# VectorE's order of work in a windowed attention: where the maxima are merged and where the heads are scaled

## The chip, the cores and the metric

The kernel runs on one core of a Trainium2 chip. The metric is the device time of one execution in microseconds (us); lower is better. PE, DVE, ACT, POOL and SP in the rows are TensorE, VectorE, ScalarE, GpSimd and SyncE.

## The reference

The reference is a small model of two layers, each a cross-attention and a mixture of experts, on x of shape (16, 256, 128) with a context of (16, 1601, 128). Only the first attention matters here. Its heads have 8 features, 16 of them:

```
q = heads(layernorm(x) @ Wq.T + bq);  k, v = heads(ctx @ Wk.T + bk), heads(ctx @ Wv.T + bv)
scores = where(mask == 0, -1e12, einsum('bhsd,bhtd->bhst', q, k) / sqrt(8))
x = x + (softmax(scores) @ v) @ Wp.T + bp
```

The mask is one for all batches. It leaves few keys, so the kernel works on windows of 512 keys and skips a window in which no query keeps a key; in this run one window of each batch is worked on. The layer's experts, the second attention and its experts follow, and the change touches none of them.

## The kernel before, in words

`l0_attention` (from L402) works through the live windows in a loop of two rounds, eight windows written out in each, on all five engines at once; semaphores order them. A window has 16 heads in four quads of four, and 256 queries in two tiles, so a quad has eight score tiles of 128 queries by 512 keys. A window's program is 16 steps (`STEPS_B`), four for each quad, with two score tiles in each. Each engine has its own list of what it does at step g, and it works through that list in order; where a wait holds it, everything behind stays.

The softmax takes two passes over the scores. In the first, TensorE computes a score tile into one of two PSUM buffers (`one_score`, L617), and VectorE takes its masked row maximum into one column of m_win (`reduce_one`, L938; the trace shows it as a custom instruction and an accumulator read). `one_score` waits until the reduction two scores before it is done, because there are only two buffers. In the text "score j" and "reduction j" are the j-th of the eight of a quad; a step holds an even and an odd one.

When all eight are reduced, `raise_max` (L951 to L960) merges the quad's maxima with those of earlier windows of the batch and splits the negative maximum into three bf16 parts, neg_m. It is five small operations, each waiting for the one before, and each needs the last reduction's result. It signals m_ready. TensorE waits for that in `turn_max` (L628), one step into the next quad, between its even score and the shifted scores: it turns the parts into rows, ScalarE moves them beside the queries (L824), and in the second pass TensorE computes the scores with the maximum taken off (`shifted_scores`, L637 and L641), ScalarE exponentiates them (L830), and TensorE multiplies by the values (`values`, L650). The second pass runs six to eight steps behind the first. TensorE's order in a step is even score, turn (steps 1, 5, 9 and 13), shifted scores, odd score, values, and then one of the smaller jobs: the context's turn and the keys' and values' projections of the next window (L600, L605, L610), the turn of outputs (L662), and at steps 14 and 15 of a window that finishes a batch the turn of the heads and their projection (L670, L677).

GpSimd takes the difference of old and new maxima and keeps the new ones (`keep_max`, L552 to L556, behind m_ready); ScalarE turns the difference into the factor alpha (L818). VectorE also rescales and adds outputs (L973, L981), takes the keys' remainders (L910, L915), and, for the batch that the window before completed, inverts the sums (`invert_sums`, L988 and L990), scales the heads by them (`give_heads`, L1003) and adds the projection to x (`add_to_x`, L1019). The last three stand in conditional blocks (`dve.If(finish != 0)`), since the first window has no finished batch behind it; 15 windows take them.

SyncE's queue loads for the next window: k_parts is stored, then, once step 5's values have freed the buffers (half_free), k_st and q_st are loaded, and then the next context.

VectorE's order before: at the last step of each quad it reduces both scores and then merges the quad's maxima; only then does it reduce the next quad's first score. At step 12, behind the second reduction, it inverts the sums and scales the heads in one block.

Of the kernel before, what the change touches and what calls it, by code (L numbers as in the profile page):

```python
# [22 lines left out]
KT = W // P  # L23
# [373 lines left out]
STEPS_B = QUADS * KT  # L397
# [4 lines left out]
def l0_attention(nc, x_sb, xlnT, spare, mask_bf, maskT, flags, ident, ident_bf, ctx, w, bias_row, q_parts, k_parts,  # L402
# [5 lines left out]
    with ExitStack() as st:  # L408
# [485 lines left out]
        def _(dve):  # L894
# [13 lines left out]
            def take_high(win):  # L908
                dve.wait_ge(sem["k_high"], ONE + win + 1)
                dve.scalar_tensor_tensor(key_rest[:], ps_m[:], bk, key_parts[:, 0, :], ALU.add,  # L910
                                         ALU.subtract).then_inc(sem["k_rest"], 1)

            def take_mid(win):
                dve.wait_ge(sem["k_mid"], ONE + win + 1)
                dve.tensor_tensor(key_parts[:, 2, :], key_rest[:], key_parts[:, 1, :],  # L915
                                  ALU.subtract).then_inc(sem["k_split"], 1)
# [18 lines left out]
            def reduce_one(wi, quad, j):  # L935
                scores_in.wait()
                c = quad * HQ + j
                dve.tensor_tensor_reduce(masked[:, j % 2, :], ps_s[j % 2][:], mask_bf[:, j // 4, wi, :], 1.0,  # L938
                                         NO_MAX, ALU.add, ALU.max, m_win[:, c:c + 1]).then_inc(sem["s_sb"], 1)

            def slot(of, at):
                return of[:, at:at + 1] if isinstance(at, int) else of[:, bass.ds(nc.s_assert_within(
                    at, 0, B, skip_runtime_bounds_check_because="set to B, then to a batch"), 1)]

            def raise_max(done, quad, b):
                s = Steps(dve, sem["dve_steps"], dve.snap(steps))
                c = slice(quad * HQ, (quad + 1) * HQ)
                m_old = m_all[:, bass.ds(b, 1), c].rearrange("p o c -> p (o c)")
                dve.wait_ge(sem["m_kept"], ONE + done * QUADS + quad)
                dve.wait_ge(sem["s_sb"], ONE + done * QUADS * HQ + (quad + 1) * HQ)  # L950
                s.mark(dve.tensor_tensor(m_new[:, c], m_old, m_win[:, c], ALU.max))  # L951
                s.settle()
                s.mark(dve.tensor_scalar(neg_m[:, c, 0], m_new[:, c], -1.0, None, ALU.mult))
                s.settle()
                s.mark(dve.scalar_tensor_tensor(m_rest[:, c], m_new[:, c], -1.0, neg_m[:, c, 0], ALU.mult,
                                                ALU.subtract))
                s.settle()
                s.mark(dve.tensor_copy(neg_m[:, c, 1], m_rest[:, c]))
                s.settle()
                dve.tensor_tensor(neg_m[:, c, 2], m_rest[:, c], neg_m[:, c, 1],  # L960
                                  ALU.subtract).then_inc(sem["m_ready"], 1)
                dve.reg_add(steps, steps, s.n)
# [4 lines left out]
            def scale_state(at, hw, count):  # L967

                s = Steps(dve, sem["dve_steps"], dve.snap(steps))
                dve.wait_ge(sem["acc_done"], ONE + count - 1)  # L970
                dve.wait_ge(sem["alpha_ready"], ONE + count - 1)
                by_head = alpha[:, hw * 2 * HQ:(hw + 1) * 2 * HQ].unsqueeze(2).broadcast_to([P, 2 * HQ, DV])
                s.mark(dve.tensor_tensor(state_of(at, hw), state_of(at, hw), by_head, ALU.mult))  # L973
                s.settle()
                dve.reg_add(steps, steps, s.n)

            def add_outputs(at, hw, count):

                dve.wait_ge(sem["oT_ps"], ONE + count)
                got = ps_m[:].rearrange("p (g d) -> p g d", d=32)[:, :, 0:DV]  # L980
                dve.tensor_tensor(state_of(at, hw), state_of(at, hw), got, ALU.add).then_inc(sem["acc_done"], 1)  # L981

            def invert_sums(at, count):

                s = Steps(dve, sem["dve_steps"], dve.snap(steps))
                acc_b = slot(acc, at).rearrange("p o c d -> p (o c) d")
                dve.wait_ge(sem["acc_done"], ONE + count)
                s.mark(dve.tensor_tensor(l_sum[:].unsqueeze(2), acc_b[:, :, D0:DV], acc_b[:, :, D0:DV], ALU.max))  # L988
                s.settle()
                s.mark(dve.reciprocal(inv_l[:], l_sum[:]))  # L990
                s.settle()
                dve.reg_add(steps, steps, s.n)

            def give_heads(at, given):

                s = Steps(dve, sem["dve_steps"], dve.snap(steps))
                acc_b = slot(acc, at).rearrange("p o c d -> p (o c) d")
                dve.wait_ge(sem["headsT_ps"], ONE + given)
                for t in range(QT):
                    of = acc_b.rearrange("p (a t i) d -> p a t i d", t=QT, i=4)[:, :, t, :, 0:D0]  # L1000
                    by_head = inv_l[:].rearrange("p (a t i) -> p a t i", t=QT, i=4)[:, :, t, :].unsqueeze(
                        3).broadcast_to([P, QUADS, 4, D0])
                    ins = dve.tensor_tensor(heads[:, t, :].rearrange("p (a i d) -> p a i d", i=4, d=D0), of, by_head,  # L1003
                                            ALU.mult)
                    if t + 1 < QT:
                        s.mark(ins)
                ins.then_inc(sem["heads_ready"], 1)
                s.settle()
                dve.wait_ge(sem["heads_ready"], ONE + given + 1)
                dve.reg_add(steps, steps, s.n)  # L1010

            def add_to_x(b, given):

                dve.wait_ge(sem["x_biased"], ONE + 2)
                dve.wait_ge(sem["y_ps"], ONE + given + 1)
                at = (b - 1) * QT if isinstance(b, int) else nc.s_assert_within(
                    (b - 1) * QT, 0, (B - 2) * QT, skip_runtime_bounds_check_because="only taken where b > 0")
                x_b = x_sb[:, bass.ds(at, QT), :]
                dve.tensor_tensor(x_b, x_b, ps_m[:, S:2 * S].rearrange("p (t e) -> p t e", t=QT),  # L1019
                                  ALU.add).then_inc(sem["x_done"], 1)  # L1020

            def window(done, wi, b, c, finish):
                at = dve.snap(before)
                for g in range(STEPS_B):
                    f, k = g // KT, g % KT
                    reduce_one(wi, f, 2 * k)
                    if g == STEPS_B - 1:
                        with dve.If(finish != 0):
                            add_to_x(b, dve.snap(n_given))
                            dve.reg_add(n_given, n_given, 1)  # L1030
                    reduce_one(wi, f, 2 * k + 1)
                    if k == KT - 1:
                        raise_max(done, f, b)
                    if g == 1:
                        take_high(done + 1)
                    if g == 2:
                        scale_state(at, 0, done * 2 + 1)
                        take_mid(done + 1)
                    if g == 6:
                        add_outputs(at, 0, done * 2 + 1)  # L1040
                    if g == 9:
                        scale_state(at, 1, done * 2 + 2)
                    if g == 10:
                        add_outputs(at, 1, done * 2 + 2)
                    if g == 12:
                        with dve.If(finish != 0):
                            invert_sums(at, done * 2 + 2)
                            give_heads(at, dve.snap(n_given))
                dve.reg_add(before, dve.snap(b), 0)

            each_window(dve, live, last, n, window)
            end = dve.snap(n)
            for hw in range(2):
# [1779 lines left out]
```

## Time and profile before

| | |
|---|---|
| median of three runs | 1903.3 us (1903.0 to 1905.22) |
| the profiled execution | 1906.04 us |
| its span in the profile | 1904.4 us |
| TensorE busy in the span | 1621.2 us (85%) |
| VectorE busy | 1024.6 us (54%) |
| ScalarE busy | 866.9 us (46%) |
| GpSimd busy | 321.2 us (17%) |
| mean granted clock of TensorE | 0.928 |

The profiled execution's own time stands beside its span: the span runs from the first to the last instruction. The busy shares are averages over stages with different limits; the first attention is the stretch from about 107 to 791 us. In a row of a timeline the first number is the start, the second the duration; what stands in brackets at the end is how long the engine was idle before it, and what it had waited for. Matmuls are pipelined, so the durations of neighbours overlap, and starts are what is to be compared. A few matmul records are missing from the trace.

### The profile page before, as it was taken

To read this page: it belongs to the slowest core of one execution; us is meant where nothing else is said; L and a number is where in the kernel's file an instruction comes from. 1 tells how busy PE (TensorE), PEld (TensorE's weight loads), DVE (VectorE), ACT (ScalarE), POOL (GpSimd) and SP (SyncE) were. 2 spreads that over 40 slices of the span, in tenths; PEclk is the share of its full clock that TensorE was granted. 3 is DMA by queue.
4 is the path that set the end of the run, shared out by engine and by line. 5 is a ranking of instruction groups with operands and counts; after the bars stand their busy time and mean duration, and the time that the engine had idled before them with its cause. 6 is when DMAs were issued, how large, how long until landed. Compare 5 with 4: busy or idle time off the path is not lost. (4 is left out here: it accounts for less than half of the span.)

```text
span 1904.4 us, 35796 instructions
## 1 busy us (share of the span) xinstructions
PE 1621.2 (85%) x10907; PEld 1059.6 (56%) x11005; DVE 1024.6 (54%) x3347; ACT 866.9 (46%) x1301; POOL 321.2 (17%) x556
## 2 busy tenths in 40 slices
PE   3369999998999999669999999999764999977597
PEld 2134444444444444356777777777563888864364
DVE  6547667666766766533444434444454565644343
ACT  4236555565555556523444444444252444443132
POOL 2211111111111111102010000000141000011545
PEclk9689999999999999758999999999887999967799
DMA  2434333344433332311101111111001111152322
GB/s 86 95 65 61 49 48 57 58 59 59 58 48 49 57 57 31 90 17 46 51 33 50 37 47 50 39 45 39 13 1 33 51 39 45 37 210 73 108 79 71
DMA packets 91959, 106.62 MB, mean 56 GB/s; under 512 B 11912, under 2 KB 74554, under 8 KB 90742
## 3 DMA queue, kind: packets, MB, share of 16 engines
q1 hardware_dynamic: 80886, 86.35, 21.8%
q10 hardware_dynamic: 7808, 11.54, 1.7%
q0 software_dynamic: 3072, 6.44, 1.0%
q8 instruction: 87, 1.43, 0.4%
q14 instruction: 106, 0.87, 0.2%
HBM read 71.39 MB, written 33.95 MB: 55 GB/s over the span
## 5 line engine op out<-in xcount | busy, mean ns | idle before, releaser
L938 DVE CUSTOM_DVE_ANT_0 masked<-ps_s,mask_bf 128x512 bf16<-128x512 f32 x512 | 344.6, 690 | 151.9 <-PE ps_s L617 69.4
L1451 DVE SCALAR_TENSOR_TENSOR x_sb<-e_ps_y,weight,x_sb 128x128 f32 x512 | 144.3, 344 | 281.6 <-PE e_ps_y L1269 281.6
L1269 PEld LDWEIGHTS e_ps_y<-w,e_hid 128*128 128x128 f32 x2048 | 248.2, 192 | 57.4 <-issue 34.4
L1269 PE MATMUL e_ps_y<-w,e_hid 128*128 128x128 f32 x2048 | 249.3, 275 | 0.0
L1369 ACT ACTIVATE e_hid<-e_ps_h,b 128x512 f32<-128x512 f32 x256 | 173.8, 687 | 165.0 <-PE e_ps_h L1256 159.7
L617 PE MATMUL ps_s<-k_st,q_st 128*128 128x512 bf16 x416 | 160.0, 385 | 70.9 <-DVE m_win L938 42.1
L1256 PE MATMUL e_ps_h<-xlnT,w 128*128 x448 | 210.8, 593 | 0.0
L641 PE MATMUL ps_p<-q_st,k_st 128*128 128x256 bf16 x1048 | 201.1, 274 | 0.0
L830 ACT ACTIVATE probsT<-ps_p 128x1024 f32<-128x1024 f32 x130 | 133.0, 1023 | 89.1 <-PE ps_p L641 88.3
L830 ACT ACTIVATE xln<-ps_p 128x1024 f32<-128x1024 f32 x132 | 135.1, 1024 | 81.9 <-PE ps_p L641 81.1
L641 PEld LDWEIGHTS ps_p<-q_st,k_st 128*128 128x128 bf16 x1048 | 103.0, 98 | 85.3 <-issue 1.3
L617 PEld LDWEIGHTS ps_s<-k_st,q_st 128*128 128x128 bf16 x512 | 49.9, 97 | 154.1 <-DVE m_win L938 93.4
L637 PE MATMUL ps_p<-maskT,ident_bf 128*128 128x512 bf16 x320 | 121.6, 380 | 3.5 <-issue 2.7
L1256 PEld LDWEIGHTS e_ps_h<-xlnT,w 128*128 128x128 f32 x448 | 76.5, 191 | 53.5 <-issue 53.5
L2202 DVE CUSTOM_DVE_ANT_0 b_scores<-b_ps_s,b_neg 128x768 f32<-128x768 f32 x64 | 61.1, 955 | 76.4 <-PE b_ps_s L2083 76.4
L824 ACT ACTIVATE q_st<-ps_p 3x1024 bf16<-3x1024 f32 x65 | 65.9, 1014 | 78.2 <-PE ps_p L628 78.1
L650 PE MATMUL ps_o<-probsT,v 128*9 128x256 f32 x1056 | 81.7, 381 | 5.7 <-ACT oT L806 1.0
L650 PE MATMUL ps_o<-xln,v 128*9 128x256 f32 x1056 | 81.6, 381 | 4.7
L2082 PE MATMUL b_ps_s<-b_kT,qbd 128*128 128x512 f32 x128 | 67.3, 608 | 17.4 <-DMA b_kT<-kT_scratch 17.4
L552 POOL TENSOR_TENSOR a_passed<-a_zeros 128x1 f32<-128x1 f32 x64 | 12.3, 193 | 397.5 <-DVE neg_m L960 284.7
L637 PE MATMUL ps_p<-mask_kept,ident_bf 128*128 128x512 bf16 x204 | 78.7, 386 | 0.0
L2111 PE MATMUL b_ps_o<-b_v,xln 128*128 128x64 f32 x512 | 66.7, 273 | 0.0
(331 smaller groups left out, 2564.8 us busy)
## 6 DMA issues: line engine op xcount, KB each, us to landing
k_st<-k_parts SPq DMA_DIRECT2D x128, 128.0 KB
sorted_x<-e_empty SPq DMA_DIRECT2D x16, 528.0 KB
xln<-sorted_x SPq DMA_DIRECT2D x24, 264.0 KB, 2.9
k_parts<-key_parts SPq DMA_DIRECT2D x16, 384.0 KB
q_st<-q_parts SPq DMA_DIRECT2D x32, 192.0 KB
ctx_sb<-in_ctx SPq DMA_DIRECT2D x17, 256.0 KB, 15.0
e_rows<-in_ctx SPq DMA_DIRECT2D x16, 256.0 KB, 3.1
v_scratch<-e_v_out ACTq DMA_DIRECT2D x16, 256.0 KB, 2.0
```

The costliest lines, as they stand in the source:

```text
L617: pe.matmul(ps_s[j % 2][:], q_st[:, half, h, t * P:(t + 1) * P], k_st[:, half, h, :], start=True, stop=True).then_inc(sem["s_ps"], 1)
L637: pe.matmul(bank, ident_bf[:], mask[:, k, :].unsqueeze(1).broadcast_to([P, 2, S]), start=True, stop=False)
L641: mm = pe.matmul(bank[:, c, :], k_st[:, half, h, k * P:(k + 1) * P], q_st[:, half, h, :], start=False, stop=(c == 1))
L650: mm = pe.matmul(ps_o[32 * i:32 * i + DV, quad % 2, :], v[:, half, k, h, :], probsT[quad % 2][:, k, i, :], start=(k == 0), stop=(k == KT - 1),
L830: act.activation(probsT[quad % 2][:, k].rearrange("p (a h) q -> p a (h q)", a=2), ps_p[step % 2][:], ACT.Exp, scale=SCALE0).then_inc(sem[" ...
L938: dve.tensor_tensor_reduce(masked[:, j % 2, :], ps_s[j % 2][:], mask_bf[:, j // 4, wi, :], 1.0, NO_MAX, ALU.add, ALU.max, m_win[:, c:c + 1 ...
L1256: mm = pe.matmul(ps_h[e % 2][:, half, :], w1[:, e, half * P:(half + 1) * P], xlnT[:, bass.ds(c * CH, CH)], start=True, stop=True)
L1269: mm = pe.matmul(ps_y[e % 2][:, t, :], hid[:, e % 2, half, t * P:(t + 1) * P], w2[:, e, half, :], start=(half == 0), stop=(half == 1))
L1369: act.activation(hid[:, e % 2, half, :], ps_h[e % 2][:, half, :], ACT.Gelu, bias=b1[:, e, half:half + 1]).then_inc(h_sb, 1)
L1451: dve.scalar_tensor_tensor(x_t, ps_y[e % 2][:, t, :], w_t, x_t, ALU.mult, ALU.add).then_inc(y_added, 1)
L2082: pe.matmul(ps_s[n % 2][:, 0:W], q, kT[:, half, :], start=True, stop=True)
L2111: mm = pe.matmul(ps_o[:, half, t, h, :], probsT[:, f, :], value, start=(k == 0), stop=(k == TILES1 - 1))
```

## The change

In the loop over the 16 steps of a window, the merge of quads 0, 1 and 2 moves from behind the quad's last reduction to behind the first reduction of the next quad, at steps 4, 8 and 12. The merge of quad 3 stays at the end of the last step. The scaling of the heads leaves the block of the inverted sums at step 12 and gets a conditional block of its own at the end of step 13, two reductions later. TensorE, ScalarE, GpSimd and SyncE keep their programs.

```diff
                     reduce_one(wi, f, 2 * k)
+                    if k == 0 and f:
+                        raise_max(done, f - 1, b)
                     if g == STEPS_B - 1:
                         with dve.If(finish != 0):
                             add_to_x(b, dve.snap(n_given))
                             dve.reg_add(n_given, n_given, 1)
                     reduce_one(wi, f, 2 * k + 1)
-                    if k == KT - 1:
+                    if g == STEPS_B - 1:
                         raise_max(done, f, b)
...
                     if g == 12:
                         with dve.If(finish != 0):
                             invert_sums(at, done * 2 + 2)
+                    if g == 13:
+                        with dve.If(finish != 0):
                             give_heads(at, dve.snap(n_given))
```

## Rows read from the trace of the kernel before

**Rows 1.** The page's costliest groups: line, engine, tiles, count | busy, mean ns | idle before, releaser.

```profile
L938 DVE CUSTOM_DVE_ANT_0 masked<-ps_s,mask_bf 128x512 bf16<-128x512 f32 x512 | 344.6, 690 | 151.9 <-PE ps_s L617 69.4
...
L617 PE MATMUL ps_s<-k_st,q_st 128*128 128x512 bf16 x416 | 160.0, 385 | 70.9 <-DVE m_win L938 42.1
```

**Rows 2.** Timeline of TensorE, steps 4 and 5: start us, us, what [idle before <-releaser].

```profile
496.19 0.39 PE L617 MATMUL ps_s<-k_st,q_st 128*128 128x512 bf16 x1 [0.23 <-DVE m_win L938]
...
497.60 0.62 PE L650 MATMUL ps_o<-xln,v 128*9 128x256 f32 x8
498.78 0.39 PE L617 MATMUL ps_s<-k_st,q_st 128*128 128x512 bf16 x1 [0.56 <-DVE m_win L938]
499.10 0.61 PE L628 MATMUL ps_p<-ident_bf,neg_m 128*3 128x128 bf16 x8
```

**Rows 3.** Timeline of VectorE over the same stretch, the merge of quad 0.

```profile
496.66 0.09 DVE L938 DVE_READ_ACCUMULATOR2_ANT m_win<- 128x1 f32 x1
496.91 0.17 DVE L951 TENSOR_TENSOR m_new<-m_all,m_win 128x8 f32<-128x8 f32 x1 [0.16 <-DVE m_win L938]
...
497.74 0.17 DVE L960 TENSOR_TENSOR neg_m<-m_rest,neg_m 128x8 bf16<-128x8 f32 x1
498.02 0.69 DVE L938 CUSTOM_DVE_ANT_0 masked<-ps_s,mask_bf 128x512 bf16<-128x512 f32 x1
```

**Rows 4.** Timeline of VectorE at step 9, a small operation behind a reduction.

```profile
511.61 0.08 DVE L938 DVE_READ_ACCUMULATOR2_ANT m_win<- 128x1 f32 x1
511.61 0.30 DVE L973 TENSOR_TENSOR acc<-acc,alpha 128x144 f32 x1
```

**Rows 5.** Timeline of both engines, steps 8 and 9, the merge of quad 1.

```profile
507.49 0.17 DVE L960 TENSOR_TENSOR neg_m<-m_rest,neg_m 128x8 bf16<-128x8 f32 x1
...
509.03 0.61 PE L628 MATMUL ps_p<-ident_bf,neg_m 128*3 128x128 bf16 x8
```

**Rows 6.** Timeline of TensorE, steps 11 to 14.

```profile
514.84 0.38 PE L617 MATMUL ps_s<-k_st,q_st 128*128 128x512 bf16 x1
515.15 0.62 PE L650 MATMUL ps_o<-probsT,v 128*9 128x256 f32 x8
515.70 0.39 PE L617 MATMUL ps_s<-k_st,q_st 128*128 128x512 bf16 x1
...
517.11 0.62 PE L650 MATMUL ps_o<-xln,v 128*9 128x256 f32 x8
518.09 0.39 PE L617 MATMUL ps_s<-k_st,q_st 128*128 128x512 bf16 x1 [0.37 <-DVE m_win L938]
...
520.14 0.62 PE L650 MATMUL ps_o<-xln,v 128*9 128x256 f32 x8
520.96 0.39 PE L617 MATMUL ps_s<-k_st,q_st 128*128 128x512 bf16 x1 [0.19 <-DVE m_win L938]
```

**Rows 7.** Timeline of VectorE over the same stretch.

```profile
515.39 0.69 DVE L938 CUSTOM_DVE_ANT_0 masked<-ps_s,mask_bf 128x512 bf16<-128x512 f32 x1 [0.38 <-PE ps_s L617]
...
517.95 0.69 DVE L938 CUSTOM_DVE_ANT_0 masked<-ps_s,mask_bf 128x512 bf16<-128x512 f32 x1
...
518.81 0.35 DVE L990 RECIPROCAL inv_l<-l_sum 128x32 f32<-128x32 f32 x1
519.38 0.49 DVE L1003 TENSOR_TENSOR heads<-acc,inv_l 128x128 f32<-128x128 f32 x2 [0.22 <-DVE inv_l L990]
520.20 0.69 DVE L938 CUSTOM_DVE_ANT_0 masked<-ps_s,mask_bf 128x512 bf16<-128x512 f32 x1 [0.32 <-DVE heads L1003]
```

**Rows 8.** Instructions of tile heads: idle time until each releaser, us and times.

```profile
  DVE inv_l L990: 4.2, 16
```

**Rows 9.** Timeline of VectorE where the loop of eight windows jumps back.

```profile
445.96 0.69 DVE L938 CUSTOM_DVE_ANT_0 masked<-ps_s,mask_bf 128x512 bf16<-128x512 f32 x1 [3.14 <-issue]
```

**Rows 10.** Stretches (us, busy by engine, PEclk, DMA share, GB/s), then TensorE's timeline.

```profile
566.37:566.87 0.50, 0.50 (x7) 0.39 (x4) 0.00 (x0) 0.50 (x2) 0.00 (x0) 1.00 0.05 15
...
567.03 0.38 PE L617 MATMUL ps_s<-k_st,q_st 128*128 128x512 bf16 x1
```

## The prediction

> **What bounds the kernel now.** I read the page's groups first, then the timeline of TensorE and of VectorE through one window of the first attention, and last the transfers. The first attention is 16 windows, one per batch, some 41 us each. TensorE's score matmul and VectorE's reduction of that score are a pair with two buffers between them: a score may start only when the reduction two scores back has freed its buffer. The page shows both sides of this [rows 1]: TensorE stands idle 42.1 us in front of score matmuls because VectorE's m_win was late, and VectorE stands idle 69.4 us for scores. So neither engine alone is the bound; TensorE runs dense except where VectorE has put something between two reductions. Not all of the 42.1 us is in reach. In a window the timeline of L617 shows stops at steps 1, 3, 4, 5, 13 and 14, always in the same places; the change touches what stands behind 5, 13 and 14. The replay below uses the window from 484.6 to 526 us, whose rows are shown; the others repeat these stops (16 times at steps 5 and 13; 15 times at step 14, since window 0 gives no heads).
>
> **Step 5 (merge of quad 0).** Score 0 of quad 1 starts at 496.19, the values matmuls of step 4 at 497.60, and score 2 only at 498.78 after 0.56 us of idle, with the turn of the maxima (L628) 0.32 behind it at 499.10 [rows 2]. VectorE shows why: behind the quad's last reduction it merges the maxima (L951 to L960, 496.91 to 497.91), and only at 498.02 reduces score 0, which score 2 needs [rows 3]. Undisturbed, a score follows the values by 0.55 (515.15 to 515.70) [rows 6]: score 2 could stand at 498.15, the turn at 498.47. That is 0.63 earlier than now.
>
> New order: reduction 0, merge, reduction 1. A score is reducible 0.55 after its start (514.84 to 515.39) [rows 6, 7], so reduction 0 starts at 496.74 instead of 498.02, and its accumulator read 0.61 later, at 497.35. Where does the merge start? Today L951 waits for the reduction just before it and starts 0.25 after the accumulator read's start (496.66 to 496.91) [rows 3]. In the new order the reduction it waits for is one further back. The nearest row of a small operation that does not wait for its predecessor is L973, which starts together with the accumulator read (both 511.61) [rows 4]. I take 0 to 0.08, keeping 0.25 as the other end. The five operations last 1.00 (496.91 to 497.74+0.17): maxima ready at 498.35 to 498.43, seen by TensorE 0.07 later (a reduction from 520.20, 0.69 long, lets a score go at 520.96 [rows 6, 7]): 498.42 to 498.50 against the 498.47 at which the turn could go. **Gain 0.60 to 0.63 per window.** Reduction 1, at 498.54, comes no later than today, since it now ends the group as it did before, so nothing behind it is late.
>
> **Step 9 (merge of quad 1): nothing.** TensorE has the next window's values projection (L610) between steps 8 and 9, and the turn goes at 509.03 without a wait; today's merge ends at 507.49+0.17 = 507.66, and one reduction more, 0.69, is still before the turn [rows 5]. Were this cover gone, the place would be worth what step 13 is.
>
> **Step 13 (merge of quad 2).** Score 0 starts at 515.70, so reduction 0 at 516.25 and its read at 516.86. The merge ends at 517.86 to 517.94, TensorE sees it at 517.93 to 518.01. Undisturbed, score 2 is at 517.11+0.55 = 517.66 and the turn at 517.98; today score 2 is at 518.09 [rows 6]. **Gain 0.40 to 0.43.**
>
> **Step 14 (heads).** Today reduction 1 (517.95) is followed by the inverted sums, which end at 518.81+0.35 = 519.16, a gap of 0.22, the two head products (0.49), a gap of 0.33, and reduction 2 at 520.20, for which score 4 waits until 520.96 [rows 6, 7]. Afterwards reduction 1 starts 0.11 behind the merge, as it does at 498.02 [rows 3], at 517.97 to 518.05, so the sums end at 519.18 to 519.26. Leaving the first block is bounded by those two gaps, 0.22 to 0.33: reduction 2 starts at 519.40 to 519.59 and lets score 4 go 0.76 later, at 520.16 to 520.35. Score 4 undisturbed is 520.14-0.43+0.55 = 520.26. **A further gain of 0.17 to 0.27.** The heads then stand behind reduction 3: they start near 520.7 and end near 521.2, reduction 4 starts near 521.5 and frees score 6 at 522.3. TensorE gets there at 520.26 + 1.96 for a step (515.70 to 517.66) and the turn of the heads, about 522.5; that turn itself, at 522.2, finds the heads ready. This block, 0.82 long, is paid for by VectorE's idle time in front of later reductions, such as the 0.38 at 515.39 [rows 7]; without that cover it would come back in full. The gap between sums and heads is 4.2 us in 16 times, 0.7 more than 16 x 0.22 [rows 8]: a few windows stop longer here.
>
> **Sum.** Step 5: 16 x 0.62 = 9.9. Step 13: 16 x 0.42 = 6.7. Step 14: 15 x 0.22 + 0.7 = 4.0. Together **20.6**, ends 18.5 and 21.7. No instruction is added but a second conditional block. POOL's m_diff (L553) and ScalarE's rescale of it come about 0.7 later against the scores, with steps between them and their readers. SP issues nothing new. Its loads of k_st and q_st start behind step 5's values, so they move 0.6 while the next window moves 1.26, and lose 0.64 of slack. In the tightest window transfers trickle on to 566.87 at most, with the next score at 567.03 [rows 10]: 0.5 given back there, at worst 0.3 in each of two others, 1.1 in all, so the lower end is 17.4. The profiled execution lasted 1906.0 (span 1904.4): 1885.4 by its own time. The median of the three runs is 2.7 lower than it; **1882.7** in its terms.
>
> **Rivals.**
> *The merge starts no sooner.* If the 0.25 in front of L951 is not a wait for its predecessor but belongs to any small operation behind a reduction, step 5 gains 0.43, step 13 0.24, step 14 some 0.26: 0.93 x 15 + 0.7 = 14.6, so 1888.7. Against it stands L973 [rows 4]; for it, that no row shows L951 itself behind another reduction. Chance 0.14. The Trainium skill, "VectorE: DVE Perf Modes", section "The DRAIN you can't avoid", speaks for this rival: it says that the next operation starts only once the pipe is empty and that semaphores between operations cost nothing extra. By that rule moving the wait away would save no time in front of L951 and the sum would be 14.6; the trace's L973, with no gap, differs from it.
>
> *The second conditional block costs a stall.* Place: VectorE between reductions 3 and 4 of quad 3, in each of 15 windows. Price: the one long stall of VectorE inside the loop that the profile lays to instruction issue is 3.14 us, at the jump back [rows 9]. With some 2.9 us there reduction 4 starts at 524.4 and score 6 at 525.2 instead of 522.5: 2.7 x 15 = 40 lost, 21 gained, 1922. It decides from about 1.5 us a block (0.2 of slack and 1.26 of gain). Against it: a block's exit takes 0.33 today [rows 7], and no entry shows a gap. Chance 0.05. The Trainium skill, "Runtime: NRT & Kernel Launch", section "Instruction fetch mechanics", says that a taken branch out of the blocks already fetched stalls the engine. No row here shows that for a short block.
>
> *The transfers take VectorE's place.* Were every window as tight as the one at 567 [rows 10], 0.5 x 15 = 7.2 would be given back: gain 13.4, 1889.9. Chance 0.05.
>
> **How the numbers follow.** Forecast 0.72, then 0.14, 0.05 (slower) and 0.05; 0.04 for no difference, in case a wait that I don't see takes the place of these. A measurement tells 0.2% from none, 3.8 us. Range: the forecast's ends are 1881.6 and 1885.9, the first rival gives 1888.7; with about 1 us of a run's own scatter, 1880.5 to 1890.0. Faster 0.91, same 0.04, slower 0.05.
>
> **What would show it.** Right: L951 starts with an accumulator read at steps 4, 8 and 12; no idle at L617 in steps 5, 13 and 14, the other stops unchanged; a window shorter by 1.26; L1003 behind reduction 3. The first rival shows as a 0.2 us gap before L951 and a wait at L628, the second as idle before reduction 4 of quad 3, the third as a wait for q_st or k_st at a window's first score. I am wrong if the window shrinks by under 0.8.

## The result, and the profile after

The changed kernel takes 1885.2 us (median of five runs, 1881.3 to 1886.1) against 1903.3 for the kernel before (five runs, 1902.3 to 1905.7). The ratio is 0.9892, with a 95% interval of 0.9880 to 0.9904: 1.1% faster. Applied to 1903.3 the ratio is a gain of 20.6 us. The two medians alone are 18.1 apart, and the profiled execution spans 1884.4 us instead of 1904.4, 20.0 less. The mean granted clock of TensorE is 0.928 in both profiles, so the clock is not what changed.

All of it lies in the first attention: the last addition to x (L1019) starts at 771.02 instead of 791.46, 20.4 earlier. Measured between the first and the fifteenth addition to x, a window takes 41.53 us on average before (192.63 to 774.01 us, 14 windows) and 40.25 after (189.77 to 753.32): 1.27 less, and 16 x 1.27 = 20.4. The page's groups, in the columns of [rows 1]:

```profile
L938 DVE CUSTOM_DVE_ANT_0 masked<-ps_s,mask_bf 128x512 bf16<-128x512 f32 x512 | 345.8, 690 | 146.0 <-PE ps_s L617 94.0
...
L617 PE MATMUL ps_s<-k_st,q_st 128*128 128x512 bf16 x512 | 196.6, 384 | 51.1 <-DMA q_st<-q_parts 26.3
```

Before, m_win stood behind most of TensorE's idle time at score matmuls; now the largest part is the 26 us before the very first window. VectorE's idle time in front of its reductions falls a little, from 151.9 in [rows 1] to 146.0. That the score matmul L617 stands behind 94.0 of it now and behind 69.4 before is no rise: the trace before lacks 96 of the 512 score matmuls (x416 in [rows 1]), and its list of waits puts further waits down to an unnamed releaser:

```profile
DVE masked L938 <- remote: 34.2, 32, 2.3
```

(The columns are us in total, times, longest.) In the list of waits TensorE's wait for m_win falls from 42.1 to 24.7 us. That falls short of 20.4 because idle time in that list is shorter than the delay of a start: where it showed 0.56 in [rows 2], the start was 0.63 late, and the change takes 47 such stops away.

Steps 4 and 5 of the window that [rows 2, 3] show, first on TensorE, then on VectorE:

```profile
484.01 0.39 PE L617 MATMUL ps_s<-k_st,q_st 128*128 128x512 bf16 x1 [0.24 <-DVE m_win L938]
...
485.42 0.62 PE L650 MATMUL ps_o<-xln,v 128*9 128x256 f32 x8
485.97 0.39 PE L617 MATMUL ps_s<-k_st,q_st 128*128 128x512 bf16 x1
486.32 0.61 PE L628 MATMUL ps_p<-ident_bf,neg_m 128*3 128x128 bf16 x8
```

```profile
484.57 0.69 DVE L938 CUSTOM_DVE_ANT_0 masked<-ps_s,mask_bf 128x512 bf16<-128x512 f32 x1
485.19 0.08 DVE L938 DVE_READ_ACCUMULATOR2_ANT m_win<- 128x1 f32 x1
485.19 0.16 DVE L951 TENSOR_TENSOR m_new<-m_all,m_win 128x8 f32<-128x8 f32 x1
485.38 0.18 DVE L953 TENSOR_SCALAR neg_m<-m_new 128x8 bf16<-128x8 f32 x1
...
486.01 0.17 DVE L960 TENSOR_TENSOR neg_m<-m_rest,neg_m 128x8 bf16<-128x8 f32 x1
486.29 0.69 DVE L938 CUSTOM_DVE_ANT_0 masked<-ps_s,mask_bf 128x512 bf16<-128x512 f32 x1
```

The idle 0.56 in front of score 2 is gone: it follows the values by 0.55. L951 starts together with the accumulator read (both 485.19), where it stood 0.25 behind it; over the whole trace 46 of the 48 moved merges start so, the other two 0.11 behind it, and the 16 merges of quad 3, which were not moved, still stand 0.22 to 0.23 behind it. From score 0 to the turn of the maxima it is 2.31 (486.32-484.01) instead of 2.91 (499.10-496.19): 0.60 gained. The stop of 0.24 in front of score 0 is not one that the change touches, and it is still there.

Steps 12 to 14, again TensorE, then VectorE, beside [rows 6, 7]:

```profile
502.92 0.39 PE L617 MATMUL ps_s<-k_st,q_st 128*128 128x512 bf16 x1
...
504.87 0.39 PE L617 MATMUL ps_s<-k_st,q_st 128*128 128x512 bf16 x1
505.22 0.61 PE L628 MATMUL ps_p<-ident_bf,neg_m 128*3 128x128 bf16 x8
...
506.94 0.62 PE L650 MATMUL ps_o<-xln,v 128*9 128x256 f32 x8
507.52 0.39 PE L617 MATMUL ps_s<-k_st,q_st 128*128 128x512 bf16 x1
```

```profile
506.09 0.35 DVE L990 RECIPROCAL inv_l<-l_sum 128x32 f32<-128x32 f32 x1
506.76 0.69 DVE L938 CUSTOM_DVE_ANT_0 masked<-ps_s,mask_bf 128x512 bf16<-128x512 f32 x1 [0.32 <-DVE inv_l L990]
...
507.99 0.08 DVE L938 DVE_READ_ACCUMULATOR2_ANT m_win<- 128x1 f32 x1
507.99 0.49 DVE L1003 TENSOR_TENSOR heads<-acc,inv_l 128x128 f32<-128x128 f32 x2
508.80 0.69 DVE L938 CUSTOM_DVE_ANT_0 masked<-ps_s,mask_bf 128x512 bf16<-128x512 f32 x1 [0.32 <-DVE heads L1003]
```

Score 2 and score 4 (504.87, 507.52) have no idle time left. From score 0 to score 4 it is 4.60 instead of 5.26 (520.96-515.70): 0.66 gained. Of this 0.41 lies before the turn of the maxima (505.22-502.92 = 2.30, where it was 518.41-515.70 = 2.71) and 0.25 behind it. The turn in the trace of the kernel before:

```profile
518.41 0.61 PE L628 MATMUL ps_p<-ident_bf,neg_m 128*3 128x128 bf16 x8
```

Score 4 follows the values by 0.58, not 0.55, and reduction 2 ends 0.07 before it (506.76+0.69 = 507.45), so VectorE still sets its start, though by 0.03 only.

The new block is entered without a gap (both 507.99). Behind each of the two blocks VectorE is idle for 0.32. That this is the price of leaving a block does not follow: the profile names the block's own last result as the releaser. Three helpers end with a wait for their own last result: the two in these blocks and the rescaling L973, which stands in no block and shows 0.30 all the same. The addition to x stands in a block, has no such wait, and the reduction behind it starts without a gap:

```profile
499.43 0.69 DVE L938 CUSTOM_DVE_ANT_0 masked<-ps_s,mask_bf 128x512 bf16<-128x512 f32 x1 [0.30 <-DVE acc L973]
...
512.56 0.42 DVE L1019 TENSOR_TENSOR x_sb<-x_sb,ps_m 128x256 f32 x1 [1.57 <-PE ps_m L677]
512.90 0.68 DVE L938 CUSTOM_DVE_ANT_0 masked<-ps_s,mask_bf 128x512 bf16<-128x512 f32 x1
```

So the gap goes with that wait, and not with the block. No run takes the wait away.

### The profile page after: what moved, and what is told of

The parts are those of the page before. It is cut to its first block and busy times, and to the rows that moved or that the text cites. A ratio compares the mean times of both kernels' runs of the same rounds, so it can differ in the third digit from the quotient of the medians.

```text
span 1884.4 us, 35924 instructions
## 1 busy us (share of the span) xinstructions
PE 1633.7 (87%) x11004; PEld 1060.4 (56%) x11005; DVE 1020.3 (54%) x3347; ACT 867.3 (46%) x1301; POOL 322.0 (17%) x556
## 5 line engine op out<-in xcount | busy, mean ns | idle before, releaser
L938 DVE CUSTOM_DVE_ANT_0 masked<-ps_s,mask_bf 128x512 bf16<-128x512 f32 x512 | 345.8, 690 | 146.0 <-PE ps_s L617 94.0
L617 PE MATMUL ps_s<-k_st,q_st 128*128 128x512 bf16 x512 | 196.6, 384 | 51.1 <-DMA q_st<-q_parts 26.3
L617 PEld LDWEIGHTS ps_s<-k_st,q_st 128*128 128x128 bf16 x512 | 49.9, 97 | 131.5 <-issue 70.2
```

Of the source, the lines that this page charges most:

```text
L617: pe.matmul(ps_s[j % 2][:], q_st[:, half, h, t * P:(t + 1) * P], k_st[:, half, h, :], start=True, stop=True).then_inc(sem["s_ps"], 1)
```

## The experiments

"Window" is the mean of 14 windows between additions to x, and the ratio is to the kernel before, run beside each group of kernels. The last column is what the window alone would give, 16 times its difference to 41.53.

| kernel | median, us | ratio (95%) | window, us | 16 windows, us |
|---|---|---|---|---|
| before | 1903.3 | 1 | 41.53 | |
| the change | 1885.2 | 0.9892 (0.9880 to 0.9904) | 40.25 | -20.4 |
| e1 merges only | 1898.9 | 0.9961 (0.9949 to 0.9973) | 41.01 | -8.4 |
| e2 heads only | 1901.5 | 0.9971 (0.9954 to 0.9987) | 41.30 | -3.7 |
| e3 merge of quad 1 only | 1906.2 | 1.0012 (1.0001 to 1.0023) | 41.51 | -0.3 |
| e4 wait kept | 1892.9 | 0.9937 (0.9917 to 0.9957) | 40.67 | -13.8 |
| e5 merge behind both | 1922.6 | 1.0077 (1.0051 to 1.0103) | 42.49 | +15.5 |
| e6 addition behind the merge | 1876.1 | 0.9831 (0.9802 to 0.9861) | 39.68 | -29.6 |
| e7 keys later | 1876.5 | 0.9840 (0.9809 to 0.9870) | 39.45 | -33.3 |
| e8 both | 1861.8 | 0.9770 (0.9738 to 0.9802) | 38.59 | -47.1 |

For e1 to e4 the kernel before ran at 1905.6 and for e5 to e8 at 1906.7, so the ratios are to be compared, not the medians. The intervals of e6 to e8 reach some 6 us either way, so how far these lie below the change is read from the windows first. Usual windows, the shortest that recur, take 41.20 before and 39.90 after. The diffs of e2 and e3 are against the kernel before, the others against the changed one.

**e1: the merges alone.**

```diff
-                    if g == 13:
-                        with dve.If(finish != 0):
                             give_heads(at, dve.snap(n_given))
```

> The three merges moved, heads still scaled at step 12. Theory (the heads' block holds reduction 2 at 520.2 whatever score 2 gains): step 5 gives 0.62 per window, what step 13 gives is lost again at step 14. A usual window, 41.20 before and 39.90 with the whole change, takes 40.6; time about 1893.5. Rival (the parts add up independently): 0.62 and 0.42 both stay, window 40.16, time about 1886.5.

A usual window took 40.61. The ratio is a gain of 7.4 us, less than the 9.8 that I expected and far from 16.7. Steps 12 to 14 on TensorE:

```profile
508.39 0.39 PE L617 MATMUL ps_s<-k_st,q_st 128*128 128x512 bf16 x1
...
510.35 0.39 PE L617 MATMUL ps_s<-k_st,q_st 128*128 128x512 bf16 x1
510.69 0.61 PE L628 MATMUL ps_p<-ident_bf,neg_m 128*3 128x128 bf16 x8
...
513.67 0.39 PE L617 MATMUL ps_s<-k_st,q_st 128*128 128x512 bf16 x1 [0.64 <-DVE m_win L938]
```

Score 2 comes early (510.35, 1.96 behind score 0), but score 4 stands 0.64 idle where it was 0.19 in [rows 6]; from score 0 to score 4 it is 5.28 against 5.26. The whole gain of step 13 is lost one step on, since the heads still stand in front of reduction 2.

**e2: the heads alone.**

```diff
                             invert_sums(at, done * 2 + 2)
+                    if g == 13:
+                        with dve.If(finish != 0):
                             give_heads(at, dve.snap(n_given))
```

> Only the heads moved to a block of their own at step 13, merges as before. Theory: the stops at steps 5 and 13 stay, only that at step 14 (0.27) goes; a usual window takes 40.93, time about 1898.5. If a second block cost VectorE a stall of fetching, the window would be longer than 41.2 and the time over 1903. If the rest of the whole change's 20 us beside what e1 gives belonged to the heads alone, the time would be about 1893.

A usual window took 40.90; the ratio is a gain of 5.5 us (2.5 to 8.8), the windows 3.7. Step 13 keeps its stop, step 14 has lost it:

```profile
515.54 0.39 PE L617 MATMUL ps_s<-k_st,q_st 128*128 128x512 bf16 x1 [0.36 <-DVE m_win L938]
...
517.59 0.62 PE L650 MATMUL ps_o<-xln,v 128*9 128x256 f32 x8
518.15 0.39 PE L617 MATMUL ps_s<-k_st,q_st 128*128 128x512 bf16 x1
```

So a second block has no price that reaches TensorE. By the windows e1 and e2 give 8.4 and 3.7, 12.1 together, and the whole change 20.4: the 8 between them are had only by both, since step 13's gain needs the heads out of its way. By usual windows it is 0.59 and 0.30 against 1.30, and the 0.41 between them is what step 13 gains.

**e3: the merge of quad 1 alone.**

```diff
+                    if k == 0 and f == 2:
+                        raise_max(done, f - 1, b)
...
-                    if k == KT - 1:
+                    if k == KT - 1 and f != 1:
                         raise_max(done, f, b)
```

> Only the merge of quad 1 moved (step 8), the other two and the heads as before. Theory: TensorE's values projection covers it, so no gain: window 41.20, time within 0.1% of 1903.3, L617 idle at steps 5, 13 and 14 as before. Rival (each merge is worth the same): about 5.5 less, 1897.8, window 40.85.

A usual window took 41.18 and the ratio shows no gain (1.0001 to 1.0023), just over the 0.1% that I had allowed. TensorE's wait for m_win is 42.3 us (42.1 before), and the stops stand where they stood:

```profile
496.92 0.39 PE L617 MATMUL ps_s<-k_st,q_st 128*128 128x512 bf16 x1 [0.55 <-DVE m_win L938]
...
516.23 0.39 PE L617 MATMUL ps_s<-k_st,q_st 128*128 128x512 bf16 x1 [0.37 <-DVE m_win L938]
519.09 0.39 PE L617 MATMUL ps_s<-k_st,q_st 128*128 128x512 bf16 x1 [0.19 <-DVE m_win L938]
```

**e4: the whole change, with the wait for the predecessor kept.**

```diff
-                dve.wait_ge(sem["s_sb"], ONE + done * QUADS * HQ + (quad + 1) * HQ)
+                dve.wait_ge(sem["s_sb"], ONE + done * QUADS * HQ + (quad + 1) * HQ + behind)
...
-                        raise_max(done, f - 1, b)
+                        raise_max(done, f - 1, b, 1)
```

> The whole change, but the moved merges also wait for the reduction just ahead of them. Theory (the 0.25 us in front of L951 was the wait for its predecessor, and TensorE's turn has no slack behind the merge): L951 starts 0.25 after the accumulator read again, L628 waits some 0.2 at steps 5 and 13, window about 40.27, time about 6 us above the whole change (1889 to 1891). Rival (the start of L951 decides nothing): window 39.90, time as the whole change.

The gap came back (0.24 below) in VectorE's timeline, and TensorE's turns at steps 5 and 13 then wait; step 9's does not:

```profile
489.46 0.08 DVE L938 DVE_READ_ACCUMULATOR2_ANT m_win<- 128x1 f32 x1
489.70 0.17 DVE L951 TENSOR_TENSOR m_new<-m_all,m_win 128x8 f32<-128x8 f32 x1 [0.16 <-DVE m_win L938]
```

```profile
490.83 0.61 PE L628 MATMUL ps_p<-ident_bf,neg_m 128*3 128x128 bf16 x8 [0.20 <-DVE neg_m L960]
500.76 0.61 PE L628 MATMUL ps_p<-ident_bf,neg_m 128*3 128x128 bf16 x8
509.96 0.61 PE L628 MATMUL ps_p<-ident_bf,neg_m 128*3 128x128 bf16 x8 [0.18 <-DVE neg_m L960]
```

A usual window took 40.37 and the ratio is a gain of 12.0 us instead of 20.6: the wait in front of L951 was worth 6.6 us by the windows and 8.6 by the ratio. This sets up by hand the delay that the first rival expected (it gave a gain of 14.6; e4 has 13.8 by the windows); the change does not have it.

**e5: the merges one reduction further back.**

```diff
-                    if k == 0 and f:
-                        raise_max(done, f - 1, b)
...
                     reduce_one(wi, f, 2 * k + 1)
+                    if k == 0 and f:
+                        raise_max(done, f - 1, b)
```

> The whole change, with the moved merges one reduction further back, behind the next quad's second reduction. Theory (the turn waits for the merge as soon as it comes later): the merge then waits for score 1, which TensorE gives behind the shifted scores, so at step 5 the turn comes at 499.5 instead of 498.47 and at step 13 at 519.0 instead of 517.98; no stop at step 14; a window takes 41.9, about 2.0 more than 39.90, time about 1915, slower than before the change. Rival (what matters is only that reductions are not held up): window 39.9 or less, time 1883.

It is slower than the kernel before by 0.8% (a usual window takes 42.20), a little more than expected (41.9). At steps 5 and 13 the turn waits 1.04 each time:

```profile
509.61 0.61 PE L628 MATMUL ps_p<-ident_bf,neg_m 128*3 128x128 bf16 x8 [1.04 <-DVE neg_m L960]
519.67 0.61 PE L628 MATMUL ps_p<-ident_bf,neg_m 128*3 128x128 bf16 x8
529.72 0.61 PE L628 MATMUL ps_p<-ident_bf,neg_m 128*3 128x128 bf16 x8 [1.04 <-DVE neg_m L960]
```

So the place behind the first reduction is the only one of the three that gains: in front of it reductions are held, behind the second TensorE's turn is.

**e6: the addition to x behind the last merge.** The stops that are left were now tried in the same way.

```diff
                     reduce_one(wi, f, 2 * k + 1)
                     if g == STEPS_B - 1:
                         raise_max(done, f, b)
+                        with dve.If(finish != 0):
+                            add_to_x(b, dve.snap(n_given))
+                            dve.reg_add(n_given, n_given, 1)
```

(and the same block is gone from between the two reductions.)

> The whole change, and at step 15 the addition to x stands behind the last merge instead of between the last two reductions. Theory (the stop of 0.51 at step 1 comes from that addition's wait of 1.57 for TensorE, which holds the last reduction, the merge and the next window's first reduction): the stop goes in 14 windows, window 39.4, time about 7 us below the whole change, 1876. Rival (the next window's first score is held by transfers then): waits for q_st or k_st at the first score, gain under 3 us.

The gain is larger than the 7 us that I expected: 9.2 below the change by the windows, 11.6 by the ratio ((0.9892-0.9831) x 1903.3). A usual window takes 38.90, 1.00 less, where I had 0.5. I had counted one stop and there were two. In the changed kernel the windows start like this:

```profile
512.24 0.38 PE L617 MATMUL ps_s<-k_st,q_st 128*128 128x512 bf16 x1
...
513.65 0.39 PE L617 MATMUL ps_s<-k_st,q_st 128*128 128x512 bf16 x1 [0.17 <-DVE m_win L938]
...
515.69 0.39 PE L617 MATMUL ps_s<-k_st,q_st 128*128 128x512 bf16 x1 [0.51 <-DVE m_win L938]
```

Score 1 also stops, at step 0, because reduction 7 stands behind the addition. From score 0 to score 2 it is 3.45 there, and 2.44 in e6. Now the transfers show, as the rival had it, though they do not take the gain away: 5 waits, 2.9 us together. The mean window lies 0.78 above the usual one, where with the change alone it was 0.35; over 14 windows that is 6.0 us, of which these waits are about half, and the rest is not explained. One of the waits:

```profile
506.01 0.39 PE L617 MATMUL ps_s<-k_st,q_st 128*128 128x512 bf16 x1 [0.57 <-DMA q_st<-q_parts]
```

The addition, now entered behind the merge's short operations, has an idle 0.28 in front of it in this window, where the change's new block, entered behind a reduction of 0.69, had none:

```profile
506.55 0.42 DVE L1019 TENSOR_TENSOR x_sb<-x_sb,ps_m 128x256 f32 x1 [0.28 <-issue]
```

**e7: the keys' remainders between reductions.**

```diff
+                    if g == 2:
+                        take_high(done + 1)
+                    if g == 3:
+                        take_mid(done + 1)
...
-                    if g == 1:
-                        take_high(done + 1)
-                    if g == 2:
+                    if g == 5:
                         scale_state(at, 0, done * 2 + 1)
-                        take_mid(done + 1)
```

(The added lines stand behind the first reduction of a step.)

> The whole change, and VectorE takes the keys' remainders between the two reductions of steps 2 and 3 and rescales at step 5, instead of doing these behind steps 1 and 2. Theory (the stops of 0.42 and 0.23 at steps 3 and 4 come from the wait of 1.6 for the keys in front of reductions that could run): both go, 0.79 per window by the starts, window 39.1, time about 12 us below the whole change, 1870 to 1872. Rival (the keys' chain to the next window's loads bounds the window): waits for q_st or k_st at the first score, gain under half.

A usual window took 39.11, as expected, 0.79 less than after the change; the kernel is 12.9 us below the change by the windows and 9.9 by the ratio, against 12 expected. TensorE's wait for m_win is 10.1 us. L910 now starts with an accumulator read and no idle time, where it had 1.60 in front of it:

```profile
474.75 0.08 DVE L938 DVE_READ_ACCUMULATOR2_ANT m_win<- 128x1 f32 x1
474.75 0.75 DVE L910 SCALAR_TENSOR_TENSOR key_rest<-ps_m,a0bqk,key_parts 128x512 f32<-128x512 f32 x1
```

**e8: both.** The edits of e6 and e7 together.

> Both rearrangements of e6 and e7 on top of the whole change. Theory: they add up, window 38.6, time about 19 us below the whole change, 1863 to 1866, less what transfers take where a window's first score now waits for q_st or k_st (up to 0.5 per window, 7 us). Rival: the transfers bound it, no better than the better one of e6 and e7.

They add up, to more than the 19 expected since e6 gives more: 26.7 us below the change by the windows, 23.2 by the ratio, and a usual window of 38.10 (1.80 less, where e6 and e7 had 1.00 and 0.79). It is the fastest kernel of the study, 2.3% under the one before (0.9738 to 0.9802). In the list of waits (us in total, times, longest) what is left at score matmuls inside the windows is small:

```profile
PE ps_s L617 <- issue: 2.5, 1, 2.5
PE ps_s L617 <- DVE m_win L938: 1.2, 2, 0.8
PE ps_s L617 <- DMA q_st<-q_parts: 0.5, 2, 0.3
```

So hardly any stop of TensorE's is left in the windows for VectorE's order to remove.

## Why the prediction was right

The forecast was 1882.7 us, a gain of 20.6. The median was 1885.2, 2.5 above it; the gain was 20.6 by the ratio, 20.4 by the windows and 18.1 by the medians. The forecast rests on its terms, which the windows show one by one; that the ratio meets it to the decimal is luck.

- **Step 5**: 0.60 to 0.63 forecast, 0.60 found. **Step 9**: nothing; e3 shows it by itself. **Steps 13 and 14**: 0.42 and 0.22 forecast, 0.41 and 0.25 found. The stops at steps 1, 3 and 4 stayed as they were (0.51, 0.42 and 0.23).
- **The start of L951**: with the accumulator read, as L973 did in [rows 4]; e4 shows that the gap was the wait for the predecessor, and what it was worth. The Trainium skill ("VectorE: DVE Perf Modes", "The DRAIN you can't avoid") has a semaphore between chained operations cost nothing extra in its measurement, but the same section adds that a next operation that is not held starts earlier. The prediction left this addition out, so the section speaks for the first rival less plainly than it says there. For a small operation behind a reduction the wait is not free here: the same L951 stands 0.25 behind the accumulator read's start with it and 0 without.
- **A slip in the first rival's sum.** It counts all three stops in 15 windows, while two of them stand in 16: 16 x 0.67 + 15 x 0.26 + 0.7 = 15.3, not 14.6. The range is hardly moved by it.
- **Two small misses that cancel.** I let TensorE see the merge 0.07 after its end, from a reduction and a score. It takes 0.13 to 0.14 (486.18 to 486.32; in e4 490.70 to 490.83), and this holds the turn back by 0.03. On the other side L951 started at 0, at the early end of my 0 to 0.08.
- **The second block's stall** did not occur: no gap at its entry, 0.32 behind it, and e2, which has the block alone, gains. The 0.32 came out at the upper end of my 0.22 to 0.33, but I had called it the block's exit, and in the trace it goes with the helper's wait for its own last result. **The transfers** gave back little: one wait of 0.23 us for q_st is seen at a window's start in the changed kernel's trace. With the faster windows of e6 it is 2.9 in all, so the slack that I estimated was near its end.
- **VectorE's 69.4 us of idle time for scores**, as I read it in [rows 1], is too low, since the trace lacks score matmuls; nothing in the sum used it.
- **What was right without being said.** I wrote the gains of steps 13 and 14 as terms to be added. e1 shows that step 13's term alone is worth nothing; the sum was right only since both edits were made together.
- **A stop that I overlooked** stands outside the change: the odd score of step 0, 0.17. It shows in 12 windows of the kernel before, though not in the one that I replayed, and e6 brought it to light.

## What to carry to other kernels

Where two engines hand tiles over in two buffers, look for what the slower list puts between two hand-overs, and move it to a place where its own reader is still some way off. The gain is at most the stop that it caused (nothing at step 9, where there was none), less what its reader then waits, and one hand-over too far turned a gain of 20 us into a loss of 15. Place a short chain behind an independent operation, so that its first wait is already met. Test the parts of such an edit together and apart, since a stop that is removed can be refilled by the next one on the same engine.

## What the runs showed that I had not expected

What a wait on VectorE's own last result costs depends on what that result is. Behind a reduction's accumulator read, L951 stood 0.22 to 0.26 us after the read's start in all 64 merges before, and 0 after it when one independent reduction stood between (485.19 against 489.46 to 489.70 in e4). Inside the merge each operation also waits for the one before, and there the gap is only 0.03 (485.19+0.16 to 485.38). Behind a helper that ends with such a wait, the next reduction stood 0.30 to 0.32 later. Why these differ is not shown.

And the signal from VectorE to TensorE took 0.13 to 0.14 us behind the merge's last operation in these runs, against about 0.07 behind a reduction.
